# The rotated q and k rows in DRAM scratch: another row order, and six loads a head in place of four

**Profile.** One profiled execution on the slowest core, in us unless ns is written; L12 is line 12 of the kernel. 1 busy time (PEld: TensorE's weight loads), 2 busy tenths in 40 slices (PEclk: granted clock), 3 DMA queues, 4 the chain that ended last, 5 costly groups with the idle time before them and its releaser, 6 DMA issues. The chain is left out here.

```text
span 770.2 us, 15526 instructions; the slowest of 8 cores (757.6 to 770.2 us)
## 1 busy us (share of the span) xinstructions
PE 677.3 (88%) x4712; PEld 404.3 (52%) x4712; DVE 510.9 (66%) x702; ACT 378.8 (49%) x707; POOL 524.2 (68%) x269
## 2 busy tenths in 40 slices
PE   1599998889398999999999999999999999979874
PEld 0267776667155545555455555455554555436541
DVE  4997888748465556766666665666666667855475
ACT  2752342200145556556556565565565656736243
POOL 2975678628187659679596695786975957935245
PEclk9999999999669899999999999999999999979985
DMA  8800244545131101111111111111110100000002
GB/s 247 274 3 29 98 143 156 160 155 148 47 105 46 52 26 63 54 39 63 29 52 63 33 57 55 37 62 39 49 62 27 60 15 15 3 15 10 6 29 83
DMA packets 28429, 52.18 MB, mean 68 GB/s; under 512 B 6878, under 2 KB 11614, under 8 KB 26910
## 3 DMA queue, kind: packets, MB, share of 16 engines
q1 hardware_dynamic: 28350, 51.19, 20.2%
HBM read 33.76 MB, written 14.74 MB: 63 GB/s over the span
## 5 line engine op out<-in xcount | busy, mean ns | idle before, releaser
L882 ACT ACTIVATE p_exponentials<-banks 128x512 f32<-128x512 f32 x512 | 278.4, 596 | 173.0 <-PE banks L931 172.3
L176 DVE TENSOR_REDUCE maxima<-banks 128x1 f32<-128x1024 f32 x240 | 281.5, 1216 | 120.7 <-PE banks L165 120.6
L908 POOL TENSOR_TENSOR p_exp_sums<-p_exp_sums,p_exponentials 128x1024 f32<-128x1024 f32 x124 | 291.0, 2382 | 5.5 <-ACT p_exponentials L882 5.5
L908 POOL TENSOR_TENSOR p_exp_sums<-p_exponentials 128x1024 f32<-128x1024 f32 x31 | 73.3, 2381 | 120.2 <-ACT p_exponentials L882 120.2
L939 PE MATMUL banks<-p_exponentials,v 128*32 128x256 f32 x2048 | 150.2, 401 | 0.0
L931 PE MATMUL banks<-rows_of_head 98*128 98x512 f32 x256 | 100.8, 455 | 3.5 <-DMA rows_of_head<-p_minus_max_lo 3.1
L931 PE MATMUL banks<-p_q_rows,p_k_rows 98*128 98x512 f32 x256 | 97.3, 442 | 2.9 <-ACT p_exponentials L882 2.8
L939 PEld LDWEIGHTS banks<-p_exponentials,v 128*32 128x32 f32 x2048 | 55.2, 112 | 60.1 <-issue 39.6
L165 PE MATMUL banks<-p_k_rows,p_q_rows 96*128 96x512 f32 x256 | 73.0, 404 | 8.6 <-DVE maxima L176 8.6
L165 PE MATMUL banks<-rows_of_head 96*128 96x512 f32 x224 | 68.1, 422 | 7.9 <-DVE maxima L176 7.9
L931 PEld LDWEIGHTS banks<-rows_of_head 98*128 98x128 f32 x256 | 45.4, 196 | 51.3 <-issue 45.7
(11 more groups left out here) (130 smaller groups left out, 805.8 us busy)
## 6 DMA issues: line engine op xcount, KB each, us to landing
scratch_k<-p_rotated_hi SPq DMA_DIRECT2D x8, 512.0 KB, 3.2
scratch_k<-p_rotated_then_lo SPq DMA_DIRECT2D x8, 512.0 KB, 3.9
p_k_rows<-scratch_k SPq DMA_DIRECT2D x8, 512.0 KB
rows_of_head<-scratch_k SPq DMA_DIRECT2D x7, 512.0 KB
p_cos_sin_cos<-in_rope SPq DMA_DIRECT2D x4, 768.0 KB, 10.1
rows_of_head<-scratch_k SPq DMA_DIRECT2D x9, 256.0 KB
x<-in_x SPq DMA_DIRECT2D x8, 256.0 KB, 11.6
x_other_half<-in_x SPq DMA_DIRECT2D x8, 256.0 KB, 9.4
```

What stands on the lines that cost most here:

```text
L176: dve.tensor_reduce(mx[:, h % 2, r // 2, r % 2:r % 2 + 1], scores, AX.XY, ALU.max).then_inc(used, 1)
L882: act.activation(ex[:, kt % RING, c * 512:(c + 1) * 512], p_b[:, c, :], ACT.Exp, scale=SCALE).then_inc(exp_done, 1)
L908: pool.tensor_tensor(dst, first, ex[:, k % RING, :], ALU.add).then_inc(added, 1)
```

**Timings so far.**

- time, median of 3: 769.97 us (768.97 to 771.47)
- the profiled execution's own time: 771.71 us
- span of the profiled core: 770.2 us (all cores 757.6 to 770.2)
- PE (TensorE matmul) busy: 677.3 us, 88% of the span
- DVE (VectorE) busy: 510.9 us, 66%
- POOL (GpSimd) busy: 524.2 us, 68%
- ACT (ScalarE) busy: 378.8 us, 49%
- mean granted TensorE clock: 0.94 of full speed
- DMA packets: 28429, 52.18 MB

**Computes.**

```python
x = x + 0.5 * ffn(layernorm(x), weight_q, weight_scale, bias)        # int8 feed-forward, scaled per row
y = layernorm(x)                                                      # x is (4, 2048, 512)
q = rope((y @ Wq.T + bq).reshape(b, l, 16, 32).transpose(0, 2, 1, 3))
k = rope((y @ Wk.T + bk).reshape(b, l, 16, 32).transpose(0, 2, 1, 3))
v = (y @ Wv.T + bv).reshape(b, l, 16, 32).transpose(0, 2, 1, 3)
attn = softmax(einsum('bhsd,bhed->bhse', q, k) / sqrt(32))
x = x + einsum('bhse,bhed->bhsd', attn, v).transpose(0, 2, 1, 3).reshape(b, l, 512) @ Wo.T + bo
x = x + 0.5 * ffn(layernorm(x), weight_q, weight_scale, bias)
```

**Change tried.** The scratch keeps its size and shape, but is addressed as rows in another order: for a tile's row p, its high and low part and its even and odd rows lie next to each other. A head's rows are read with six loads of 32 rows, 16 outermost and the even and odd row within, in place of four loads of 32 or 64 rows. The stores go to the new places with the same number of issues.

```diff
-N_LOADS = 4
-
-def rows_of_head(scratch, h, tokens):
-    return scratch[h // (H // 2), :, :, h % (H // 2) * HD // 2:(h % (H // 2) + 1) * HD // 2, tokens]
+HI, LOW = 0, 1
+Q_PARTS, K_PARTS = (HI, LOW, HI), (HI, HI, LOW)
+N_LOADS = len(Q_PARTS) + len(K_PARTS)
+
+def rows_in_scratch(scratch):
+    rows = scratch.rearrange("g part odd p t -> (g part odd p) t")
+    return rows.rearrange("(g p part odd) t -> g p part odd t", g=2, p=P, part=2)
+
+def load_parts(sp, scratch, h, parts, rows, tokens, loaded):
+    first = h % (H // 2) * (HD // 2)
+    of_head = rows_in_scratch(scratch)[h // (H // 2), first:first + HD // 2]
+    for n, part in enumerate(parts):
+        sp.dma_start(rows[n * HD:(n + 1) * HD, tokens].bitcast(F32), of_head[:, part, :, tokens]).then_inc(loaded, 16)
 
 def load_q_rows(sp, d, h, q_rows, loaded):
-    q = rows_of_head(d["q"], h, slice(0, OWN))
-    sp.dma_start(q_rows[0:2 * HD, :].bitcast(F32), q).then_inc(loaded, 16)
-    sp.dma_start(q_rows[2 * HD:ROWS, :].bitcast(F32), q[0]).then_inc(loaded, 16)
+    load_parts(sp, d["q"], h, Q_PARTS, q_rows, slice(0, OWN), loaded)
 
 def load_k_rows(sp, d, h, k_rows, loaded, tokens=slice(0, SEQ)):
-    k = rows_of_head(d["k"], h, tokens)
-    sp.dma_start(k_rows[0:HD, tokens].bitcast(F32), k[0]).then_inc(loaded, 16)
-    sp.dma_start(k_rows[HD:ROWS, tokens].bitcast(F32), k).then_inc(loaded, 16)
+    load_parts(sp, d["k"], h, K_PARTS, k_rows, tokens, loaded)
...
         def store_rotated(r):
...
-            rows = (d["q"] if j < 2 else d["k"])[j % 2, :, :, :, at:at + CHUNK]
+            rows = rows_in_scratch(d["q"] if j < 2 else d["k"])[j % 2]
             sp.wait_ge(rope_hi, r + 1)
-            sp.dma_start(rows[0].rearrange("a p t -> p a t"), rh[:, r % 2].bitcast(F32)).then_inc(rh_stored[r % 2], 16)
+            sp.dma_start(rows[:, HI, :, at:at + CHUNK], rh[:, r % 2].bitcast(F32)).then_inc(rh_stored[r % 2], 16)
             sp.wait_ge(rope_lo, r + 1)
-            sp.dma_start(rows[1].rearrange("a p t -> p a t"), rr[:, r % 2]).then_inc(rl_stored[r % 2], 16)
+            sp.dma_start(rows[:, LOW, :, at:at + CHUNK], rr[:, r % 2]).then_inc(rl_stored[r % 2], 16)
```

**After the run.** New time over old: 0.9419, so faster.

The changed kernel takes 725.24 us (median), the kernel before 769.8 us: a ratio of 0.9419 with a 95% interval of 0.9379 to 0.946, 44.6 us less, three times the forecast gain and below the forecast range. Slow runs, in which the cores were granted a lower clock, are left out of the comparisons: here one of the four runs after, 775.74 us at 0.82 to 0.91, and further down one of the two runs of six loads in the old row order, 894.26 us at 0.84 to 0.89. The profiled execution after took 724.91 us; its cores span 719.4 to 723.3 us, those of before 757.6 to 770.2. It was the slowest core before, so its 49.3 us are more than the kernel gained; the other cores gained 38.2 to 48.2 us.

A forecast was written before the change was run, and what follows sets the result against it. The first block's end, where SyncE waits for the output weight, was taken as the bound. Terms of 9.6, 1 to 3, 2 to 3 and at most 1 us made about 15 us: 755 us, 8 times in 10 between 746 and 762.

The forecast's parts named there:

- At most 1 us in the later heads: Attention's heads after head 2: their rows are read far ahead, so at most 1 us gain was counted there.
- The rival, that bursts on all 16 engines delay the small transfers: Small transfers of maxima and sums delayed 2 us in each of 14 heads, less 9.6 us: 788 us; slower: chance 0.03.
- The first block's end waits for the output weight, 9.6 us: End of first block: weight lands near 191 to 193 us, before arithmetic ends; attention starts about 197.1, not 206.69 us.
- All old loads on two engines: First block's end: head's rows 23.1 us at 51 GB/s from 180.82 us, weight's share 2.6 us more, giving 206.5 us.
- A shorter gap gives back 1 to 3 us of clock: Attention's start: the clock had fallen to 0.50 in the gap; a shorter gap may return 1 to 3 us.
- Head 2's rows landing late between 240 and 255 us, 2 to 3 us: TensorE idles 3.1 us there at clock 0.77, where head 2's rows, on two engines, should land; 2 to 3 us gain.

**Why the prediction was wrong.**

**What moved the time.** A head's rows were read by 2 to 4 of the 16 DMA engines and are now read by all. Of 49.3 us gained on core 1 (44.6 us in the kernel's time), the largest part, 28.4 us, comes from one 4 KB transfer in each of 12 later heads, in which rows of the head three ahead are read; it turns the row sums into columns. Issued some 11 us after the rows, it landed only when they were done, and VectorE, in order, and then TensorE stood behind it; in six of these heads TensorE's clock fell besides. With that transfer and the waits for it left out of the kernel before, the 14 heads after the first took 405.3 us; with the change 405.7, before 434.1. On the eight cores that is 403.5 to 405.7, 403.8 to 406.1 and 422.8 to 434.1 us. The row order itself is worth nothing: the old order read in twelve loads of 16 rows took 725.11 us, the changed kernel 725.24.

**At most 1 us in the later heads, as their rows "are read far ahead": the step that failed, by 27 us.** It asked only whether the rows come in time, and they did: read as before, but without the small transfer, they cost these heads nothing. It did not ask what is issued behind them. The view of waits had VectorE waiting 27.2 us for that transfer, and TensorE 16.5 us for maxima. Rows read far ahead still held up the small transfer issued next.

**The rival, that bursts on all 16 engines delay the small transfers (788 us): the reverse.** The right transfers, the wrong sign. A burst that the profile shows done within 8 us of its issue is over before the small transfer is issued, 11 us after it; the slow reading was what delayed it.

**The first block's end waits for the output weight, 9.6 us: right, and the term was short.** The gap between the last maximum of the first block and the attention's first matmul closed from 10.10 to 0.57 us. The attention began 14.6 us earlier, as the last maximum came 5.0 us earlier too, at 191.6 in place of 196.6 us: before, TensorE had waited 2.19 us at 164 us for head 0's own rows, and then, with the clock at 0.50 from 166 to 169 us, ran twelve matmuls in 1.36, 1.91 and 1.65 us for each four in place of 1.09. Together that is 3.8 of the 5.0 us. Another 1.0 us is none of the change's doing: TensorE's very first matmul began at 16.04 us before and 15.07 after, long ahead of the first changed transfer, at 73 us. The forecast looked at the last loads of the block and not at the first.

**All old loads on two engines, and so the weight there at 206.5 us, "as seen": right sum, wrong count.** A load of 64 rows, two parts of two blocks of 16 evenly spaced, showed a share of 0.25 to 0.27, 4 engines; one of 32 rows 0.13. With 2 outermost in the loads of the first block alone the attention began at 216.3 us, 9.6 us later than before; with 2 in all loads the kernel took 887.3 us. The agreement of that sum was chance: it left out what was still under way when it began (a share of 0.67 from 181 to 184 us), and that each engine moves less when all 16 are busy (222 GB/s, or 14 each, against 51 for two, or 25.5 each). The Trainium skill, page "DMA: Bandwidth & Descriptors", section "Why a DMA increments its semaphore by 16 and not by 1", says that a DMA issued from SyncE runs on the largest number of engines, up to 16, that divides the outermost sizes of both its sides. By that rule, the shares for 2 and 16 outermost agree (0.13 and about 0.96), and the load of 64 rows agrees if its two outer dimensions count as one of 4.

**A shorter gap gives back 1 to 3 us of clock: nothing there, and more elsewhere.** The clock falls to 0.50 at the start of the attention after as before, and in both the first exponential starts 8.2 us after the first matmul. It falls though the gap is gone: TensorE was busy for 1.41 of the 3 us from 188 us, in the last maxima, and the clock was 0.65 in the 3 us from 191 us. What the clock did give back lay behind other waits that went: 1.65 us in the twelve matmuls above, 3.0 in the first head, below, and an estimated 10 us in the later heads, where six before ran at a mean of 0.95 with TensorE busy 30.2 to 30.6 us each, and six at 1.00 with 28.7 to 28.8.

**Head 2's rows landing late between 240 and 255 us, 2 to 3 us: right place, wrong cause, 6.3 us.** TensorE's wait of 3.1 us there was for the rows of the negated maximum, another small transfer, issued at 238.95 us behind the rows of head 3; the clock fell in it, and the stretch up to the head's end took 7.1 us in place of 4.1.

**What is inferred.** The trace names no engine for a transfer. That the small ones wait in the queues of the very engines that read the rows is read from their landing at the moment when the share drops, at 398 us before and at 377 us with all loads on 2 engines. The Trainium skill, page "DMA: Bandwidth & Descriptors", section "Queues, rings and completion order", says that SyncE and ScalarE each have one ring on each DMA engine, consumed in order; these landings agree with it. No run issued the small transfers from another engine, so it stays open whether that alone would have freed them.

**What to carry to other kernels.**

Look at the DMA share while a large load is under way: 0.13 here meant 2 of 16 engines and a load with 2 outermost, whose shape, not its bytes, set its time. Turn the order of dimensions so that 16 stand outermost, or cut the load so that they do. And when a load is off the path, ask which small transfers are issued behind it, and which engine works in order behind those: a wait of 27 us on an engine that is busy two thirds of the time can be the path.

**What the runs showed of the hardware that was not expected.**

A wait of VectorE of 2.58 us for the small transfer cost TensorE 1.6 us in one head before (379 to 409 us); one of 8.33 us, with 2 outermost in all six loads and so 2 engines, cost 7.24 us. TensorE's clock fell behind such waits in six of the 12 heads before, and in all 12 with the loads on 2 engines: its mean on core 1 was 0.965 after, 0.94 before and 0.88 with those loads, where the 14 heads took 525.6 us, 119.9 us more than after.

The product that normalises a head's output, on VectorE, took 0.43 us before and 1.77 us after, for the same 128 x 256 values (by tile, core 1, before and then after: ns min/median/max):

```profile
L819 DVE TENSOR_TENSOR p_o_out<-p_o_raw,p_one_over_sum x15: 424/426/1542, 280.5 to 710.4; 128x256 f32<-128x256 f32 x15
```

```profile
L826 DVE TENSOR_TENSOR p_o_out<-p_o_raw,p_one_over_sum x15: 426/1772/1773, 257.8 to 661.0; 128x256 f32<-128x256 f32 x15
```

In the head before from 379 to 409 us it starts at 406.09 us, after GpSimd's last addition had ended at 404.03; in one after, from 348 to 376 us, it starts at 371.35 us and runs until 373.12, just past the end of GpSimd's last addition, 372.84. The Trainium skill, page "SBUF — State Buffer", section "SBUF: two separate sides", says that a VectorE instruction with two SBUF inputs and a GpSimd one that reads SBUF take a shared port pair in turn, each for a whole instruction. The times here agree with it. It costs no time yet: with the change TensorE waited 1.0 us in all for VectorE's maxima in the attention.
